# Four chained cross-attention blocks on eight cores: merged first loads, products ahead of the data, a new instruction order and 23 added products at 14 waits

## The chip, the cores and the metric

The kernel runs on the 8 cores of one Trainium2 chip. Each core takes 4 of the 32 batch entries, and no core waits for another. The metric is the device time in microseconds (us) of the slowest core. TensorE multiplies and transposes, VectorE and ScalarE work on its results, GpSimd does elementwise work, and SyncE issues every transfer.

## What is computed

Four blocks run one after the other on x of shape (32, 64, 256), with a context of shape (32, 64, 128). Cut to what matters here:

```
layer 0: m = ctx @ W_mem.T; a = softmax(x @ m.T / 16); c = a @ m
         x = rmsnorm(x + sigmoid([x, c] @ W_gate.T + b_gate) * c) * norm_w
layer 1: causal self-attention, 16 heads of 16, rotary, two experts chosen by token type
         cross-attention to ctx, 16 heads of 8
         gated MLP of width 688, both experts
layers 2, 3: layernorm; q = x @ Wq; k, v = ctx @ Wkv, 16 heads of 64; softmax with a media mask
         x = x + tanh(gate) * (attention @ Wo)
         x = x + tanh(gate) * (gelu(layernorm(x) @ W1) @ W2)
```

## The kernel before, in words

A core's 256 rows are two tiles of 128 rows, tile 0 and tile 1 (the argument `g`). Every step is a small function per tile and often per half `c` of the heads. The program is four long lists of calls, one each for TensorE, ScalarE, VectorE and GpSimd, written out by hand; each engine goes through its own list strictly in order. Functions of the same name in several lists are the parts of one step: `m_s(3, 0, 1)` on TensorE computes layer 3's scores of tile 0, half 1; on VectorE it takes the row maxima; on ScalarE it does the exponentials; `m_p` on VectorE normalises; `m_pT` transposes on TensorE and is copied out by ScalarE; `m_pv` multiplies by the values. Half 1 is exponentiated by ScalarE head by head in eight pieces (`BY_HEAD`, `exps`, L917), half 0 in one piece (L922).

Results of TensorE go to eight banks of PSUM. The table `BANK_USES` says which use follows which in each bank; `fill` (L279) makes TensorE wait until the earlier uses of a bank have been read, and semaphores `filled` and `drained` per bank count along. A step's own data waits come after that.

The products of layers 2 and 3 that make keys and values from the context (`m_k`, `m_v`, 16 calls of eight products or so) depend only on loads. They stand between the dependent steps in TensorE's list and cover waits there.

Weights of the MLP of layer 1 and of most of layers 2 and 3 are used as two 16-bit halves: `w_high` on VectorE or ScalarE (L1409, L842) makes the upper half of a chunk of 512 columns, `w_low` on GpSimd (L1639) the rest, and one product becomes three (`mm3`, L351).

SyncE's list (L317 to L343) issues ten small loads (L319), then thirteen weight parts (L327). Layer 2's last weights overwrite the space of layer 3's keys-and-values weights, so it waits until all eight `m_k(3, ...)`, `m_v(3, ...)` results are filled, and only then issues them (L335). Then it waits for both `down` results of layer 1 and issues layer 3's other four parts (L341) into the space of layer 1's weights:

```
for g in range(NT):
    for c in range(2):
        for use in (f"k{c}.3", f"v{c}.3"):
            n, v, _, _ = counts[use, g]
            sp.wait_ge(filled[n], v)
```

At the start, `l0_memory` needs the context and W_mem, `l0_scores` needs x transposed, the constants, and `bf_masks`, a bf16 copy of four masks that ScalarE makes from the constants (`setup_masks`). `l0_gate_x` needs the gate weights and the bias row, which is part of `params`. GpSimd clears two value buffers of each tile (`setup_zeros`, L1615) after its first two reciprocal roots.

Of the kernel before, what the change touches and what calls it, by code (L numbers as in the profile page):

```python
# [140 lines left out]
def build_program(nc, A, out):  # L141
    ctx = ExitStack()
    with ctx:
# [25 lines left out]
        bf_masks = sb("bf_masks", [P, C_ROPE], BF16)  # L169
# [15 lines left out]
        xT_all, cT_all = sb("xT", [P, KD, NT * P]), sb("cT", [P, NT * P])  # L185
# [36 lines left out]
        gate0 = [t[:, D:2 * D] for t in e[0]]  # L222
        act1 = [[e[0][g][:, 0:D], e[0][g][:, D:2 * D], e[1][g][:, 0:D]] for g in range(NT)]
# [90 lines left out]
        def _(sp):  # L314
            for to, name, src in ((cT_all[:], "cT", "ctx_T"), (w0[:, 0:W0_GATE], "w0_mem", "w0_mem"), (cst[:], "cst", "constants"),
# [1476 lines left out]
```

## Time and profile before

| | |
|---|---|
| median of 3 runs | 196.4 us (196.3 to 196.92) |
| the profiled execution | 196.44 us |
| its span, first to last instruction on the slowest core (core 2) | 194.7 us |
| spans of the eight cores | 189.6 to 194.7 us |
| TensorE busy | 173.0 us (89%) |
| ScalarE, VectorE, GpSimd busy | 112.6, 105.5, 75.6 us |
| share of TensorE in the chain that ended last | 67% |
| TensorE's granted clock, mean by core | 0.939 to 0.964 |
| TensorE instructions | 2030 products, 2030 weight loads |

The 1.7 us between the profiled execution and its span lie before and after the instructions. TensorE's busy time includes the time that a product takes longer at the lower clock. A clock of 1.00 is 2.4 GHz, of 0.50 is 1.2 GHz. Of the 21.7 us in which TensorE is idle, 3.8 are before the first product and some 2.7 after the last.

### The profile page before, as it was taken

Reading aid. Unit: us, or ns where it says so; the run is one execution under the profiler, and the core shown is the slowest. Engines: PE = TensorE matmul, PEld = TensorE weight load, DVE = VectorE, ACT = ScalarE, POOL = GpSimd, SP = SyncE. Lnnn points to the kernel's source line nnn. Section 1 sums busy time; section 2 is a strip of 40 time slices with the busy share of each in tenths; the row PEclk is TensorE's granted clock in tenths of the full one; section 3 lists DMA queues with packets and bytes.
Section 4 is the critical chain, followed back from the end, with each engine's and each line's share of the span. In section 5 each row is a group of like instructions: output and inputs, shape, how many; then the busy total and the mean of one; then the engine's idle time right before and its main releaser. Section 6 shows DMA issues by size and latency. Waiting matters only on the chain.

```text
span 194.7 us, 5108 instructions; the slowest of 8 cores (189.6 to 194.7 us)
## 1 busy us (share of the span) xinstructions
PE 173.0 (89%) x2030; PEld 135.8 (70%) x2030; DVE 105.5 (54%) x238; ACT 112.6 (58%) x334; POOL 75.6 (39%) x88
## 2 busy tenths in 40 slices
PE   2899999999999889999999969788899885997894
PEld 2677677765837469947958849578788665886793
DVE  0212957977748564845554644447545648426532
ACT  2413364648797883751545847668875398456640
POOL 0001620811698587666006208029754300423300
PEclk9969999999999969999999995599999999589999
DMA  7899999996000000000000899400000000000001
GB/s 123 255 339 320 337 341 344 314 342 242 3 0 0 3 0 3 2 2 3 3 2 0 268 276 338 202 3 0 3 2 3 3 0 3 0 3 0 3 0 56
DMA packets 4263, 20.17 MB, mean 104 GB/s; under 512 B 720, under 2 KB 1808, under 8 KB 2320
## 3 DMA queue, kind: packets, MB, share of 16 engines
q1 hardware_dynamic: 4240, 19.85, 31.5%
q8 instruction: 16, 0.26, 0.6%
q14 instruction: 7, 0.06, 0.1%
HBM read 19.59 MB, written 0.26 MB: 102 GB/s over the span
## 4 chain that ended last, share of the span: by engine, by line
PE 67%; ACT 10%; DVE 8%; issue 8%; POOL 4%; DMA 1%; SPq 0%; ACTq 0%; DVEq 0%; POOLq 0%
PE bank_B L351 18%; PE bank_D L351 13%; PE bank_A L351 11%; ACT bank_B L917 4%; PE bank_C L351 3%; PE bank_B L631 2%; PE bank_B L442 2%; POOL wA L1639 2%; PE bank_D L649 2%; PE bank_B L473 2%; PE bank_A L649 2%; PE bank_B L649 2%; ACT pT L1003 1%; DVE bank_A L1292 1%; DMA w<-in_w_mem 1%
## 5 line engine op out<-in xcount | busy, mean ns | idle before, releaser
L1639 POOL TENSOR_TENSOR wA<-wA 128x512 f16<-128x512 f32 x34 | 39.4, 1174 | 37.8 <-ACT wA L842 28.7
L1639 POOL TENSOR_TENSOR wB<-wB 128x512 f16<-128x512 f32 x16 | 18.6, 1174 | 1.4 <-ACT wB L842 1.4
L1610 POOL TENSOR_TENSOR stats<-stats,neghalf 128x1 f32<-128x1 f32 x8 | 4.5, 558 | 31.5 <-ACT pT L858 31.5
L1645 POOL TENSOR_TENSOR stats<-stats,neghalf 128x1 f32<-128x1 f32 x8 | 4.4, 551 | 29.0 <-DVE stats L1229 29.0
L351 PEld LDWEIGHTS bank_D<-k,wA 128*128 128x128 f16 x192 | 10.9, 98 | 0.7 <-issue 0.5
L842 ACT ACTIVATE wA<-wA 128x512 f16<-128x512 f32 x16 | 9.6, 624 | 3.2 <-DMA wA<-in_w 2.7
L351 PE MATMUL bank_D<-k,wA 128*128 128x128 f16 x192 | 11.4, 219 | 0.0
L1409 DVE CAST wA<-wA 128x512 f16<-128x512 f32 x18 | 10.1, 580 | 2.4 <-POOL wA L1639 2.4
L842 ACT ACTIVATE wB<-wB 128x512 f16<-128x512 f32 x16 | 9.9, 634 | 0.0
L917 ACT ACTIVATE bank_C<-bank_C,mx 128x64 f32<-128x64 f32 x32 | 9.4, 311 | 0.1
L351 PE MATMUL bank_B<-wA,at 128*128 128x256 f16 (+1 forms) x52 | 8.1, 301 | 0.8 <-DVE at L1452 0.8
L351 PE MATMUL bank_B<-wA,k 128*128 128x512 f16 x36 | 8.6, 379 | 0.0
L649 PE MATMUL bank_D<-pT,vm 64*64 64x64 f32 x128 | 5.9, 258 | 2.1 <-ACT pT L842 2.1
L917 ACT ACTIVATE bank_B<-bank_B,mx 128x64 f32<-128x64 f32 x24 | 7.0, 300 | 0.9 <-DVE mx L1335 0.9
L917 ACT ACTIVATION_READ_ACCUMULATOR bank_C<-bank_C,mx 128x1 f32 x32 | 7.4, 231 | 0.0
L351 PE MATMUL bank_D<-wB,at 128*128 128x256 f16 x48 | 7.4, 315 | 0.0
L351 PEld LDWEIGHTS bank_B<-wA,at 128*128 128x128 f16 (+1 forms) x52 | 5.1, 104 | 3.3 <-issue 1.1
L649 PEld LDWEIGHTS bank_D<-pT,vm 64*64 64x64 f32 x128 | 5.4, 170 | 2.3 <-ACT pT L842 2.3
L351 PE MATMUL bank_D<-wA,at 128*128 128x256 f16 x48 | 6.5, 297 | 0.0
L1292 DVE SCALAR_TENSOR_TENSOR bank_A<-e,bank_A 128x256 f32<-128x256 f32 x2 | 3.1, 1528 | 6.4 <-ACT e L908 6.4
L351 PEld LDWEIGHTS bank_D<-wB,at 128*128 128x128 f16 x48 | 5.3, 113 | 1.5 <-issue 0.2
L303 POOL TENSOR_TENSOR k<-kcT,cst 128x1024 f32<-128x1024 f32 x2 | 3.8, 1906 | 6.1 <-ACT vc L842 6.1
(308 smaller groups left out, 456.2 us busy)
## 6 DMA issues: line engine op xcount, KB each, us to landing
wA<-in_w SPq DMA_DIRECT2D x7, 1024.0 KB, 17.3
wB<-in_w SPq DMA_DIRECT2D x6, 1024.0 KB, 23.2
wA<-in_w SPq DMA_DIRECT2D x2, 1536.0 KB, 20.6
wA<-in_w SPq DMA_DIRECT2D x1, 768.0 KB, 17.5
w<-in_w_gate SPq DMA_DIRECT2D x1, 512.0 KB, 6.5
par<-in_params SPq DMA_DIRECT2D x1, 269.0 KB, 7.1
xT<-in_x_T SPq DMA_DIRECT2D x1, 256.0 KB, 4.9
x<-in_x_rows SPq DMA_DIRECT2D x1, 256.0 KB, 7.4
```

The costliest lines, as they stand in the source:

```text
L351: last = nc.tensor.matmul(out_ap, lhsT, rhs, start=start and i == 0, stop=stop and i == len(terms) - 1)
L442: last = nc.tensor.matmul(ps[of_sequence(a), b * P:(b + 1) * P], y_all[g][:, i, k, of_sequence(b)], w, start=i + k == 0, stop=i + k == KD)
L473: last = nc.tensor.transpose(ps[:, j * P:(j + 1) * P], e[c][g][:, j * P:(j + 1) * P], ident)
L631: last = nc.tensor.matmul(ps[of_sequence(b), r * S:(r + 1) * S], Q[g][own, r, of_sequence(b)], KMt[n][g][own, r, b, :], start=False, stop= ...
L649: last = nc.tensor.matmul(ps[of_sequence(a), at:at + S], VMt[n][g][own, b, j, a, :], PT[a][g][own, at:at + S], start=True, stop=True)
L842: return nc.scalar.activation(dst, src, ACT.Copy)
L917: last = nc.scalar.activation(ps[:, own], ps[:, own], ACT.Exp, bias=mx[c][g][:, 0, h:h + 1], accum_out=mx[c][g][:, 1, h:h + 1])
L1292: nc.vector.scalar_tensor_tensor(ps[:, D:2 * D], gate0[g], 1.0, ps[:, D:2 * D], ALU.add, ALU.mult).then_inc(s0[g]["gated"], 1)
L1409: nc.vector.tensor_copy(split_parts(n, i)[0], loaded_chunk(n, i)).then_inc(s_high[n], 1)
L1610: nc.gpsimd.tensor_tensor(stats[g][:, 9:10], stats[g][:, 6:7], neghalf[:], ALU.pow).then_inc(sems["r"], 1)
L1639: nc.gpsimd.tensor_tensor(lo, loaded_chunk(n, i), hi, ALU.subtract).then_inc(s_split[n], 1)
L1645: nc.gpsimd.tensor_tensor(stats[g][:, 9:10], stats[g][:, 8:9], neghalf[:], ALU.pow).then_inc(sM[g]["r"], 1)
```

## The change

**First loads.** The context and W_mem are one transfer, `first`; x transposed goes ahead of the constants; the constants are 398 columns and not 494, because the four masks come as bf16 pairs inside them and `bf_masks` is a view of them, so ScalarE's `setup_masks` goes; the bias row is a load of its own of 1 KB, and `params` has 256 columns fewer and goes behind the rows of x. There are ten small loads as before.

```diff
-            for to, name, src in ((cT_all[:], "cT", "ctx_T"), (w0[:, 0:W0_GATE], "w0_mem", "w0_mem"), (cst[:], "cst", "constants"),
-                                  (xT_all[:], "xT", "x_T"), (w0[:, W0_GATE:], "w0_gate", "w0_gate"), (par[:], "par", "params"),
-                                  (x_all[:, :, 0:D], "x", "x_rows"), (tok[:], "tok", "tok"), (pos_i[:], "pos", "pos"),
+            for to, name, src in ((w0[:, 0:W0_GATE], "cT", "first"), (xT_all[:], "xT", "x_T"), (cst[:], "cst", "constants"),
+                                  (w0[:, W0_GATE:], "w0_gate", "w0_gate"), (bias_row[:], "bias", "bias"), (x_all[:, :, 0:D], "x", "x_rows"),
+                                  (par[:], "par", "params"), (tok[:], "tok", "tok"), (pos_i[:], "pos", "pos"),
...
-        bf_masks = sb("bf_masks", [P, C_ROPE], BF16)
+        bf_masks = cst[:, C_MASKS:C_ROPE].bitcast(BF16)
```

**Products ahead of the data.** VectorE first fills 256 columns with ones, and TensorE multiplies them as 512 bf16 columns six times into the bank of `mem`, before `l0_memory(0)`. GpSimd's `setup_zeros` moves to the head of its list.

```diff
+            def warm_up():
+
+                pe.wait_ge(s_set["warm"], 1)
+                for _ in range(WARM):
+                    nc.tensor.matmul(bank[counts["mem", 0][0]][:], warm_tile[:, 0:P], warm_tile[:], start=True, stop=True)
...
+            def setup_warm():
+                nc.vector.memset(e[1][1][:, 0:D], 1.0).then_inc(s_set["warm"], 1)
```

**Products of constants at waits.** `fill` issues up to three products of 448 bf16 columns of the masks, after the wait for the bank and ahead of the step's waits for data: 23 in all, before 14 steps.

```diff
+FILLER = {("s", 1): 2, ("c0", 1): 2, ("q1.2", 0): 1, ("q0.2", 0): 2, ("t1.2", 1): 3, ("wo.2", 1): 1, ("s0.3", 0): 1,
+          ("s1.3", 1): 2, ("t1.3", 0): 1, ("pv1.3", 0): 1, ("t1.3", 1): 2, ("t0.3", 1): 1, ("pv1.3", 1): 3,
+          ("x2T.3", 1): 1}
...
                 pe.wait_ge(drained[n], before)
+            for _ in range(FILLER.get((use, g), 0)):
+                nc.tensor.matmul(bank[n][:, 0:FILL_N], bf_masks[:, M_ID:M_ID + P], bf_masks[:, 0:FILL_N], start=True, stop=True)
```

**New orders and banks.** All four lists are permuted and `BANK_USES` is rewritten. On TensorE most key and value products of layers 2 and 3 come at other places. The core of it:

```diff
             l1_pT(0, 1)
+            l1_pT(0, 0)
+            m_v(2, 1, 0)
...
+            l1_cpv(0, 0)
+            l1_cpv(0, 1)
             l1_x2T(1)
-            l1_cpv(0, 1)
-            l1_cpv(0, 0)
+            l1_cd(0)
             l1_cq(1)
-            l1_cd(0)
-            l1_cs(1, 0)
+            m_v(3, 1, 1)
             l1_cs(1, 1)
             l1_x3T(0)
-            m_k(3, 0, 0)
-            m_v(3, 1, 1)
+            l1_cs(1, 0)
             l1_gu(0, 0)
...
+            l1_x3T(1)
             l1_down(0, 1)
-            l1_x3T(1)
-            m_v(3, 1, 0)
-            l1_down(0, 2)
+            m_k(3, 0, 1)
             l1_gu(1, 0)
...
             m_q(2, 0, 0)
-            m_k(3, 0, 1)
             m_xT(2, 1)
...
             m_s(2, 1, 0)
+            m_pv(2, 0, 1)
             m_pv(2, 0, 0)
-            m_pv(2, 0, 1)
+            m_pT(2, 1, 1)
             m_wo(2, 0, 0)
             m_pT(2, 1, 0)
             m_wo(2, 0, 1)
-            m_pT(2, 1, 1)
             m_pv(2, 1, 0)
...
+            m_s(3, 0, 1)
             m_s(3, 0, 0)
-            m_s(3, 0, 1)
             m_q(3, 1, 0)
             m_q(3, 1, 1)
+            m_pT(3, 0, 1)
             m_s(3, 1, 1)
             m_pT(3, 0, 0)
             m_s(3, 1, 0)
-            m_pT(3, 0, 1)
             m_pv(3, 0, 0)
+            m_pv(3, 0, 1)
             m_pT(3, 1, 1)
```

On ScalarE, around layers 2 and 3 (the lines after `m_xT(2, 1)`, and after `m_pT(3, 0, 1)`):

```diff
             m_xT(2, 1)
-            w_high(2, 10)
+            w_high(3, 0)
+            w_high(3, 1)
             m_s(2, 0, 1)
+            m_q(2, 1, 1)
             m_s(2, 0, 0)
-            m_q(2, 1, 1)
             m_q(2, 1, 0)
-            w_high(2, 11)
             m_pT(2, 0, 1)
-            w_high(2, 12)
-            w_high(3, 0)
             m_pT(2, 0, 0)
-            m_k(3, 0, 1)
-            w_high(3, 1)
-            w_high(3, 2)
+            m_s(2, 1, 1)
...
+            m_s(3, 0, 1)
+            m_q(3, 1, 0)
             m_s(3, 0, 0)
-            m_q(3, 1, 0)
             m_q(3, 1, 1)
-            m_s(3, 0, 1)
+            m_pT(3, 0, 1)
+            w_high(3, 11)
+            m_pT(3, 0, 0)
             m_s(3, 1, 1)
-            m_pT(3, 0, 1)
-            m_pT(3, 0, 0)
+            m_pv(3, 0, 0)
             m_s(3, 1, 0)
```

VectorE's list moves `setup_const` and `setup_pos` forward and `w_high(1, ...)` between other steps; GpSimd's has `l1_cspread(1)` early and three more `w_low` ahead of `l1_rsqrt(1, 1)`.

## Rows read from the trace of the kernel before

**Rows 1.** Spans and mean granted TensorE clock, two of the eight cores:

```profile
core 2: 194.7 us, clock 0.939
...
core 4: 189.6 us, clock 0.964
```

**Rows 2.** Timeline of core 2, 3.8 to 10.2 us: start us, us, engine, line, operation:

```profile
3.79 1.20 PE L351 MATMUL bank_A<-cT,w 128*128 128x128 f32 x4 [3.79 <-DMA w<-in_w_mem]
...
5.74 0.58 ACT L842 ACTIVATE bf_masks<-cst 128x448 bf16<-128x448 f32 x1 [3.73 <-DMA cst<-in_constants]
...
7.34 0.31 PE L351 MATMUL bank_A<-bf_masks 128*128 128x128 bf16 x1
...
10.16 0.30 PE L385 MATMUL bank_A<-cst,e 128*128 128x128 f32 x1 [1.12 <-DVE e L1284]
```

**Rows 3.** DMA issues of core 2: KB each, median us to landing:

```profile
xT<-in_x_T SPq DMA_DIRECT2D x1, 256.0 KB, 4.9
...
cst<-in_constants SPq DMA_DIRECT2D x1, 247.0 KB, 4.1
```

**Rows 4.** Windows of core 2: busy per engine, then clock, DMA share and GB/s, half-clock stretches:

```profile
11.40:14.80 3.40, 3.40 (x13) 2.80 (x12) 0.00 (x0) 0.28 (x1) 0.00 (x0) 0.53 1.00 323
69.40:72.80 3.40, 3.40 (x18) 2.56 (x16) 2.11 (x5) 2.98 (x18) 2.63 (x3) 0.52 0.00 0
117.00:127.20 10.20, 8.82 (x114) 7.69 (x111) 4.91 (x9) 6.52 (x25) 4.49 (x4) 0.50 0.68 251
164.90:171.70 6.80, 6.80 (x73) 5.68 (x70) 2.72 (x5) 3.77 (x8) 2.27 (x2) 0.51 0.00 0
```

**Rows 5.** The same windows view of core 2, by stages:

```profile
0.00:24.00 24.00, 18.69 (x98) 14.19 (x99) 7.53 (x27) 7.77 (x20) 3.92 (x11) 0.93 0.91 274
24.00:105.00 81.00, 78.72 (x839) 57.42 (x839) 52.88 (x117) 49.44 (x166) 40.00 (x42) 0.98 0.29 98
105.00:132.00 27.00, 22.29 (x355) 18.59 (x353) 13.20 (x26) 17.90 (x59) 9.55 (x11) 0.81 0.59 196
150.00:178.00 28.00, 23.68 (x382) 19.71 (x380) 14.41 (x28) 17.55 (x55) 7.92 (x10) 0.88 0.01 2
```

**Rows 6.** Timeline of core 2, 20.9 to 22.6 us, VectorE and GpSimd:

```profile
20.99 2.56 DVE L1248 TENSOR_SCALAR pT<-pT,cst 64x128 f32<-64x128 f32 x1
21.14 1.41 POOL L1615 MEMSET vc<- 128x768 f32 x2
```

**Rows 7.** Timeline of core 2, TensorE, the wait for x3T of tile 0:

```profile
68.94 0.83 PE L419 MATMUL bank_D<-cst,pT 128*128 128x128 f32 x4 [1.52 <-ACT pT L879]
```

**Rows 8.** Timeline of core 2, TensorE, end of layer 1 into layer 2:

```profile
99.09 2.75 PE L351 MATMUL bank_B<-wA,k 128*128 128x512 f16 x12
...
104.36 1.11 PE L351 MATMUL bank_A<-cT,wB 128*128 128x128 f32 x8
```

**Rows 9.** Timeline of core 2, TensorE, layer 2 attention:

```profile
115.08 0.97 PE L631 MATMUL bank_A<-km,k 64*64 64x64 f32 x25 [1.47 <-issue]
...
123.01 0.47 PE L649 MATMUL bank_A<-pT,vm 64*64 64x64 f32 x2 [1.38 <-issue]
...
129.72 0.97 PE L649 MATMUL bank_A<-pT,vm 64*64 64x64 f32 x26 [0.78 <-ACT pT L842]
```

**Rows 10.** Timeline of core 1, TensorE, the same place:

```profile
121.46 0.47 PE L649 MATMUL bank_A<-pT,vm 64*64 64x64 f32 x2 [3.71 <-issue]
```

**Rows 11.** Timeline of core 2, ScalarE in layer 2 attention:

```profile
116.68 0.63 ACT L842 ACTIVATE wA<-wA 128x512 f16<-128x512 f32 x1 [2.65 <-DMA wA<-in_w]
```

**Rows 12.** Timeline of core 2, DMA queue of SyncE:

```profile
105.60 0.33 SPq L335 DMA_DIRECT2D wB<-in_w  x1
106.03 3.33 SPq L341 DMA_DIRECT2D wA<-in_w  x4
```

**Rows 13.** DMA issues of core 2 between 98 and 126 us, KB each, us to landing:

```profile
wB<-in_w SPq DMA_DIRECT2D x1, 1024.0 KB, 6.4
```

**Rows 14.** Timeline of core 2, TensorE, layer 3 attention:

```profile
164.43 1.69 PE L649 MATMUL bank_D<-pT,vm 64*64 64x64 f32 x32 [2.08 <-ACT pT L842]
```

More of the change, by code:

```diff
@@ L816, in _ @@
             m_s(3, 1, 0)
-            m_pT(3, 0, 1)
             m_pv(3, 0, 0)
+            m_pv(3, 0, 1)
             m_pT(3, 1, 1)
-            m_pv(3, 0, 1)
+            m_wo(3, 0, 0)
             m_pT(3, 1, 0)
-            m_wo(3, 0, 0)
             m_wo(3, 0, 1)
@@ L1050, in _ @@
             l1_squares(0, 0)
+            l1_rows(0, 0)
             l0_tanh(1)
-            l1_rows(0, 0)
             l0_squares(1)
             m_v(2, 1, 1)
-            l1_ckv(1)
             l1_squares(1, 0)
+            m_k(2, 1, 1)
+            m_v(2, 0, 0)
             l1_rows(1, 0)
+            l1_ckv(0)
             l1_qT(0)
+            m_v(2, 0, 1)
+            l1_s(0, 1)
+            m_k(2, 1, 0)
+            l1_s(0, 0)
+            l1_pT(0, 1)
             l1_v(0)
-            m_k(2, 1, 1)
-            l1_ckv(0)
-            l1_s(0, 0)
-            l1_s(0, 1)
             l1_pT(0, 0)
+            l1_qT(1)
+            l1_pv(0, 1)
+            m_k(2, 0, 1)
             l1_pv(0, 0)
-            l1_qT(1)
-            m_v(2, 0, 1)
-            m_v(2, 0, 0)
-            l1_pT(0, 1)
-            l1_s(1, 0)
-            l1_pv(0, 1)
+            m_v(2, 1, 0)
             l1_s(1, 1)
+            w_high(2, 0)
+            w_high(2, 1)
             l1_squares(0, 1)
-            l1_pT(1, 0)
             l1_rows(0, 1)
             l1_v(1)
+            l1_s(1, 0)
             l1_x2T(0)
             l1_pT(1, 1)
-            l1_pv(1, 0)
-            l1_cq(0)
-            m_k(2, 0, 0)
-            m_k(2, 1, 0)
-            m_k(2, 0, 1)
-            w_high(2, 0)
-            w_high(2, 1)
-            l1_pv(1, 1)
+            l1_cq(0)
+            w_high(2, 2)
+            l1_pv(1, 1)
+            m_k(3, 0, 0)
+            l1_pT(1, 0)
+            w_high(2, 3)
+            l1_cs(0, 0)
+            l1_pv(1, 0)
             l1_cs(0, 1)
-            l1_cs(0, 0)
-            w_high(2, 2)
+            m_k(3, 1, 1)
+            w_high(2, 4)
+            l1_cpT(0, 0)
             l1_squares(1, 1)
@@ L1092, in _ @@
             l1_rows(1, 1)
-            m_v(3, 0, 0)
-            l1_cpT(0, 0)
+            l1_cpv(0, 0)
+            l1_cpv(0, 1)
             l1_x2T(1)
-            l1_cpv(0, 1)
-            l1_cpv(0, 0)
-            m_v(3, 0, 1)
+            m_k(3, 1, 0)
+            l1_squares(0, 2)
             l1_cq(1)
-            m_v(2, 1, 0)
-            l1_squares(0, 2)
-            w_high(2, 3)
+            m_k(2, 0, 0)
             l1_rows(0, 2)
-            l1_cs(1, 0)
             l1_x3T(0)
             l1_cs(1, 1)
-            w_high(2, 4)
+            l1_cs(1, 0)
@@ L1108, in _ @@
+            w_high(2, 5)
             l1_cpT(1, 1)
             l1_tanh(0, 0)
-            m_v(3, 1, 1)
+            w_high(2, 6)
+            l1_h(0, 0)
             l1_cpT(1, 0)
-            l1_h(0, 0)
+            l1_cpv(1, 1)
             l1_tanh(0, 1)
-            l1_cpv(1, 1)
-            w_high(2, 5)
-            m_k(3, 1, 1)
             l1_cpv(1, 0)
+            m_v(3, 1, 0)
+            l1_squares(1, 2)
+            w_high(2, 7)
             l1_h(0, 1)
-            w_high(2, 6)
-            l1_squares(1, 2)
+            l1_rows(1, 2)
@@ L1158, in _ @@
             m_pv(2, 0, 1)
-            m_s(2, 1, 1)
+            w_high(3, 2)
+            w_high(2, 14)
+            m_v(3, 0, 0)
+            m_pT(2, 1, 1)
+            w_high(3, 3)
             m_pT(2, 1, 0)
-            w_high(3, 3)
-            m_pT(2, 1, 1)
-            w_high(2, 13)
-            w_high(2, 14)
+            w_high(2, 15)
             m_pv(2, 1, 0)
+            w_high(3, 4)
+            m_pv(2, 1, 1)
             m_rows(2, 0, 1)
-            m_pv(2, 1, 1)
-            m_k(3, 0, 0)
-            w_high(3, 4)
+            w_high(3, 5)
+            w_high(3, 6)
             m_x2T(2, 0)
-            w_high(2, 15)
             m_gelu(2, 0, 0)
@@ L1174, in _ @@
             m_gelu(2, 0, 1)
-            w_high(3, 5)
+            m_k(3, 0, 1)
             m_x2T(2, 1)
-            w_high(3, 6)
+            m_v(3, 0, 1)
             w_high(3, 7)
@@ L1184, in _ @@
             w_high(3, 9)
+            m_q(3, 0, 0)
+            m_rows(3, 1, 0)
+            m_q(3, 0, 1)
+            m_xT(3, 1)
             w_high(3, 10)
-            m_q(3, 0, 1)
-            m_rows(3, 1, 0)
-            m_q(3, 0, 0)
-            m_xT(3, 1)
+            m_s(3, 0, 1)
+            m_q(3, 1, 0)
             m_s(3, 0, 0)
-            m_q(3, 1, 0)
             m_q(3, 1, 1)
-            m_s(3, 0, 1)
+            m_pT(3, 0, 1)
+            w_high(3, 11)
+            m_pT(3, 0, 0)
             m_s(3, 1, 1)
-            m_pT(3, 0, 1)
-            m_pT(3, 0, 0)
+            m_pv(3, 0, 0)
             m_s(3, 1, 0)
-            m_pv(3, 0, 0)
-            w_high(3, 11)
             w_high(3, 12)
             m_pv(3, 0, 1)
+            m_pT(3, 1, 1)
             m_pT(3, 1, 0)
-            m_pT(3, 1, 1)
             w_high(3, 13)
+            m_pv(3, 1, 0)
             w_high(3, 14)
-            m_pv(3, 1, 0)
             m_rows(3, 0, 1)
@@ L1657, in _ @@
             w_low(1, 2)
-            l1_rsqrt(0, 1)
+            l1_cspread(0)
             w_low(1, 3)
@@ L1663, in _ @@
             w_low(2, 0)
+            l1_rsqrt(0, 1)
             w_low(2, 1)
-            l1_cspread(1)
             w_low(1, 7)
+            w_low(1, 8)
+            w_low(2, 2)
+            w_low(2, 3)
+            w_low(1, 9)
             l1_rsqrt(1, 1)
-            w_low(1, 8)
-            w_low(1, 9)
+            w_low(1, 10)
             l1_rsqrt(0, 2)
-            w_low(2, 2)
-            w_low(1, 10)
-            w_low(2, 3)
+            w_low(2, 4)
             w_low(1, 11)
-            w_low(2, 4)
             w_low(1, 12)
@@ L1715, in _ @@
             w_low(3, 14)
+            w_low(3, 15)
             m_rsqrt(3, 1, 1)
-            w_low(3, 15)
 def qkv_order(w):
@@ L1765 @@
     rows = lambda v: np.broadcast_to(v.reshape(1, -1), (P, v.size))
-    params = np.concatenate(vecs + [rows(A["L0_xattn_norm_w"]), rows(A["L0_xattn_b_gate"])] + [rows(A[g]) for g in GATES], 1)
-    shared = {"constants": constants(), "params": params}
+    params = np.concatenate(vecs + [rows(A["L0_xattn_norm_w"])] + [rows(A[g]) for g in GATES], 1)
+    shared = {"constants": constants(), "params": params, "bias": A["L0_xattn_b_gate"].reshape(1, D)}
     for n in range(4):
```

270 lines of the change are left out of this document (141 added, 129 removed), and 49 rows, old and new, of the table BANK_USES.

## The prediction

> **What bounds the kernel now.** I read the spans of the cores first [rows 1]: core 2 needs 194.7 us at a mean granted clock of 0.939, core 4 needs 189.6 at 0.964. The clock time missing is (1 - 0.939) x 194.7 = 11.9 us on core 2 and (1 - 0.964) x 189.6 = 6.8 on core 4, so the whole difference of the spans, 5.1 us, is clock: TensorE is the bound, and its pace is what varies between cores. The windows by stage come next [rows 5]: from 24 to 105 us TensorE is busy 78.7 of 81 us, but in 0 to 24 it is idle for 5.3 us, in 105 to 132 for 4.7 and in 150 to 178 for 4.3. The windows at the lower level [rows 4] show the four stretches where core 2 ran at about 0.5, that is 1.2 GHz: 3.4, 3.4, 10.2 and 6.8 us, with 22.4 us of busy time in them. At 2.4 GHz that work takes half, so 11.2 us is the most that a steady clock gives back. Last come the waits ahead of those stretches: 1.12 us for the softmax of layer 0 [rows 2], 1.52 us for x3T of tile 0 [rows 7], 1.47 and 1.38 us in the middle of a run of equal products with the releaser "issue" [rows 9], 2.08 us for the copy of layer 3's transposed probabilities [rows 14]. Each of the four falls of the clock came within 2.5 us after one of them. The sum below is made on core 2 against its span and the execution's own 196.44 us, 0.04 above the median.
>
> **First loads and the six products.** Until its clock rises, TensorE is slow at the start too, though the record shows 1.00 there: four products of 128 columns take 1.20 us [rows 2] where eight take 1.11 later [rows 8]. The first product starts at 3.79, when W_mem lands. The merged load moves the same 256 KB with one issue; I take no gain for it (0 to 0.5). The first scores start at 7.34. They need x transposed, which was issued at 2.1 and took 4.9 us [rows 3] to about 7.0, behind 503 KB. Now it has 256 KB ahead of it, and the constants (4.1 us before, now third, with 48 KB fewer) land last of the two at about 6.9: 0.4 us earlier. ScalarE's mask copy of 0.58 [rows 2] goes from ahead of the copy of `mem`, inside that 0.4. Six products of 512 columns at the low pace cost about 0.4 each (twice the 0.22 of [rows 8], where twelve took 2.75), 2.6 us; begun near 0.9 us they end near 3.5, before the first load, so they cost nothing. If the clock has risen by the scores, those and the transposes gain 0.3, and the stretch at 11.4, all busy, gives 1.7. Sum of the start: 2.4 us; bounds 0.4 and 3.9 (with half of the `mem` products at the full pace).
>
> **From 24 to 105 us** the orders can gain only the 2.3 us of idle time and the clock. `setup_zeros` moves to the front: at 20.99 a VectorE operation took 2.56 us beside GpSimd's clears [rows 6], and the fused rows of tile 1 queued behind it. TensorE had other products then, so I take 0.5 of it (0 to 2). x3T of tile 0 now has `l1_cq`, a value product and one score step between it and `l1_cd(0)`, some 2.6 us where there were 2.1: 0.5 off the wait of 1.52. The stretch at 69.4 was worth 1.7; with a wait of 1.0 it may or may not come, half is 0.85. Against this, `m_k(3, 0, 1)`, 1.11 us at 104.36 [rows 8], no longer covers the wait for `m_xT(2, 1)`, which starts at 105.5 as VectorE, GpSimd and ScalarE allow: 0.9 us more idle, in which the three products at q0.2 and q1.2 stand. Three more `w_low` ahead of `l1_rsqrt(1, 1)` fit in GpSimd's idle time (41 of these 81 us, [rows 5]). Sum: 0.95; bounds -1 and 4.
>
> **From 105 to 132 us.** The two stalls of 1.47 and 1.38 [rows 9] stand at the same instruction on the other cores, 3.71 us on core 1 [rows 10], while the second weight transfers run (issued from 105.6 on [rows 12]; a DMA share of 0.59 over these 27 us, 16 us in full [rows 5]); I read them as instruction fetches behind the weights. The queue waited at 105.60 for `m_k(3, 0, 1)` [rows 12]. That product now stands near 88, so layer 2's last megabyte moves in the gap and layer 3's four start at once after `down`, near 102, and are through near 115 on the old axis (five megabytes took the 16 us). The second stall, at the value products near 121, loses its cause; the first may stay. I take 1.8 of 2.85 (bounds -4.5, two stalls of 3.7, and 2.85). ScalarE stood 2.65 us on layer 3's first part [rows 11], with the copy of the probabilities behind it. Now `w_high(3, 0)` and `(3, 1)` stand ahead of the exponentials of `m_s(2, 0, 1)`: a first megabyte took 6.4 us to land [rows 13], from about 102.3 gives 108.7, and two copies of 0.6 follow, against exponentials that began at 108.5. They start 1.2 late (0 to 2.7), and behind them queue four more ScalarE steps for which TensorE waits. The stretch of 10.2 us held 8.8 busy, a price of 4.4; with the stall behind it gone I leave one stretch of 3.4: 2.7 back (0 to 4.4). `m_pT(2, 1, 1)` goes ahead of `m_wo(2, 0, 0)`, so the wait of 0.78 [rows 9] has a product over it: 0.7. Sum: 1.8 - 1.2 + 2.7 + 0.7 = 4.0.
>
> **From 150 to 178 us.** ScalarE copies both transposed probabilities of tile 0 before the eight-piece exponentials of tile 1, and not after: the wait of 2.08 [rows 14] moves to `m_pT(3, 1, 1)`, with 0.9 left. The first exponentials go ahead of the copies of `m_q(3, 1, 0)`, which makes `m_s(3, 1, 1)` about 1.3 later, inside that estimate. 1.2 us, and half of the stretch of 6.8, all busy: 1.7. Sum: 2.9 (bounds 0 and 4.6).
>
> **The 23 products** cost 448/512 of 0.22, 0.2 us each, 4.6 in all at 2.4 GHz and 9 at 1.2. They hide where TensorE would wait anyway. The softmax waits hold most; three in a row ahead of `m_pv(3, 1, 1)` have no wait of their own. I take 1.0 uncovered (0 to 4.6).
>
> **Sum** for core 2: 2.4 + 0.95 + 4.0 + 2.9 - 1.0 = 9.25 us off. The result is the slowest of eight; the luck of the clock differed by 5.1 us between cores, so I leave the slowest one stretch of 3.4 us more, 1.7. 196.44 - 9.25 + 1.7 = 188.9 us.
>
> **A rule against the fetch reading.** The rows show TensorE idle in the middle of a run with nothing to wait for. The Trainium skill (Runtime: NRT & Kernel Launch, Instruction fetch mechanics) says that crossing a block of instructions costs a step that is mostly hidden; here 1.4 to 3.7 us are not. By the rule the stalls would not be fetches and the 1.8 us would not come, 190.7 us; I keep the trace's reading, since the transfers were under way around both.
>
> **The rivals.** (1) The clock falls late in the kernel as before: the added products don't hold it. Then 2.7 and 1.7 are missing and so is the extra for the slowest core: 196.44 - 9.25 + 4.4 = 191.6 us. For it: the waits of layers 2 and 3 are only shortened, and the small 64-column products there are weak work; stretches of 6.8 to 10.2 us stood there. 0.22. (2) No core falls at all: 1.7, 1.7 and 0.85 more, 184.7 us. 0.12. (3) The ones of the warm tile are written late: VectorE's memset starts beside GpSimd's clears, as the 2.56 us operation did [rows 6]. The six products then run from 3.3 to 5.9 and the first load waits 2.1 us: 191.0. The Trainium skill (SBUF: State Buffer, SBUF: two separate sides) has VectorE and GpSimd share a port pair as an exclusive lock, whoever starts first; the row agrees that one held the other. 0.05. (4) Slower: the 23 products are not at waits. Place: TensorE's queue in layers 2 and 3; if the data are there when it arrives, each delays the step, 4.6 us at 0.2 and about 5.8 with a quarter of them at the half pace, while no clock comes back. The moves alone are worth some 3.3 us (0.7 at the start, 0.5 + 0.5 - 0.9, 1.8 - 1.2 + 0.7, 1.2), so it decides from 3.3 us uncovered: 196.4 - 3.3 + 5.8 = 198.9. Against it, 14.3 us are idle in three stages. 0.10. (5) The parts cancel, 196.4: 0.06.
>
> **How the numbers follow.** My case has 0.45 at 188.9. Rivals 1 to 3 are faster too: 0.84 in all. A measurement of this kernel tells 0.3%, 0.6 us, from no change; rival 5 mostly lies within (0.04), 0.12 is slower. The range from 184.7 to 194.2 takes in cases 1 to 3 and the bounds of the two largest unknowns, the fetch stalls and ScalarE's wait; some 0.16 lies above and 0.04 below.
>
> **What would show it.** Right: products of 128 columns near 0.14 us from 5 or 6 us on and no half stretch before 20 us; the last operand wait of 2.56 us on VectorE gone; the second transfers over near 112; no "issue" wait above 1 us in the value products; mean clocks of 0.96 or more; `m_pv(3, 0, 0)` some 1.4 us closer to `m_xT(3, 1)`. Wrong: clocks as before with added products in the half stretches (rival 1), a first `mem` product after 5 us (rival 3), products of constants directly followed by their step without a wait (rival 4), or ScalarE idle for several us ahead of the first `w_high(3, 0)`.

## The result, and the profile after

| | before | after |
|---|---|---|
| median | 196.66 us (4 runs) | 190.22 us (4 runs) |
| ratio, with its 95% interval | | 0.9644 (0.9603 to 0.9685) |
| the profiled execution, its span | 196.44, 194.7 (core 2) | 189.87, 187.8 (core 5) |
| TensorE busy on that core | 173.0 | 173.1 |
| TensorE idle on that core | 21.7 | 14.7 |

The change took 6.4 us off by the medians and 7.0 by the ratio; 188.9 was forecast, in a range from 184.7 to 194.2. Some executions are slower at a lower granted clock on one die: the medians, here and below, count them, the ratios and their intervals don't. The spans and clocks of the cores, as in [rows 1]:

```profile
core 1: 185.3 us, clock 1.000
...
core 4: 186.2 us, clock 0.991
core 5: 187.8 us, clock 0.973
core 6: 184.5 us, clock 0.991
```

The mean clocks are 0.972 to 1.000, where they were 0.939 to 0.964. Now the start on core 5, against [rows 2], first TensorE, then VectorE and GpSimd:

```profile
1.18 2.74 PE L383 MATMUL bank_A<-e 128*128 128x512 bf16 x6 [1.18 <-DVE e L1252]
3.76 2.16 PE L371 MATMUL bank_A<-w 128*128 128x128 f32 x12
7.35 0.23 PE L371 MATMUL bank_A<-cst 128*128 128x128 bf16 x1 [1.42 <-DMA cst<-in_constants]
...
7.92 0.54 PE L304 MATMUL bank_B<-cst 128*128 128x448 bf16 x2
...
9.82 0.30 PE L409 MATMUL bank_A<-cst,e 128*128 128x128 f32 x1 [0.81 <-DVE e L1307]
```

```profile
0.85 0.27 DVE L1252 MEMSET e<- 128x256 f32 x1 [0.85 <-PEq L1811]
...
12.10 0.28 DVE L1271 TENSOR_SCALAR pT<-pT,cst 64x128 f32<-64x128 f32 x1
```

```profile
0.72 1.41 POOL L1640 MEMSET vc<- 128x768 f32 x2 [0.29 <-POOLq L1811]
```

The issues of x transposed and of the constants, at 1.15 and 1.62 us (KB each, us to landing, against [rows 3]):

```profile
xT<-in_x_T SPq DMA_DIRECT2D x1, 256.0 KB, 2.9
...
cst<-in_constants SPq DMA_DIRECT2D x1, 199.0 KB, 5.7
```

The products of `mem` run at the full pace, and finish sooner only to wait: the scores start at 7.35 us, where they started at 7.34. The ones of the warm tile took 0.27 us beside GpSimd's clears, and the operation that took 2.56 us in [rows 6] takes 0.28. Core 5 by stages, as in [rows 5], its one stretch at the lower clock last, as in [rows 4]:

```profile
0.00:24.00 24.00, 20.59 (x126) 14.44 (x127) 7.43 (x32) 9.26 (x28) 6.37 (x14) 1.00 0.89 261
24.00:102.00 78.00, 76.20 (x814) 54.76 (x813) 51.03 (x112) 49.02 (x161) 41.47 (x42) 1.00 0.36 121
102.00:127.00 25.00, 22.68 (x362) 18.66 (x361) 12.63 (x25) 15.85 (x54) 8.25 (x10) 0.80 0.53 157
...
144.00:172.00 28.00, 26.47 (x440) 21.18 (x438) 16.34 (x34) 18.97 (x59) 10.74 (x12) 1.00 0.01 2
112.80:123.10 10.30, 10.30 (x134) 8.29 (x131) 5.66 (x10) 6.78 (x25) 1.63 (x2) 0.52 0.24 87
```

Of four stretches one is left, and the stages that waited 5.3, 4.7 and 4.3 us now wait 3.4, 2.3 and 1.5. Little of that is waiting saved: the six products before the first load take 2.74 us, the 23 at 0.2 each 4.6, and these 7.3 us are about the whole 7.0 by which TensorE's idle time fell. The waits for x3T of tile 0 and, at 103 us, for `m_xT(2, 1)` are these, with `m_k(3, 0, 1)` gone from ahead of the second:

```profile
67.87 0.63 PE L443 MATMUL bank_B<-cst,pT 128*128 128x128 f32 x4 [0.32 <-ACT pT L900]
...
70.43 2.84 PE L371 MATMUL bank_B<-k,wA 128*128 128x128 f16 x48 [0.55 <-DVE k L1407]
...
103.24 0.41 PE L443 MATMUL bank_C<-cst,pT 128*128 128x128 f32 x2 [0.44 <-ACT pT L1024]
...
103.94 0.38 PE L650 MATMUL bank_B<-media_bias,cst 128*128 128x512 bf16 x1 [0.29 <-issue]
```

The first row of layer 2's attention that matters is TensorE's, the second ScalarE's and the third SyncE's queue, against [rows 9, 11, 12]:

```profile
111.05 0.63 PE L497 MATMUL bank_B<-cst,e 128*128 128x128 f32 x4 [1.48 <-DVE e L1374]
```

```profile
106.43 1.15 ACT L867 ACTIVATE wA<-wA 128x512 f16<-128x512 f32 x2 [1.59 <-DMA wA<-in_w]
107.49 0.27 ACT L938 ACTIVATE bank_B<-bank_B,mx 128x64 f32<-128x64 f32 x1
```

```profile
86.16 0.33 SPq L355 DMA_DIRECT2D wB<-in_w  x1
99.63 2.47 SPq L361 DMA_DIRECT2D wA<-in_w  x4
```

ScalarE stands 1.59 us on the first part of layer 3's weights and copies it for 1.15 before it begins the exponentials; TensorE then waits 1.48 for the probabilities, and its clock falls some 2 us after that, for 10.2 us. Cores 3 and 7 have the same pair (waits of 1.54 and 1.59, 10.2 us). Where the hold was shorter, the stall without a releaser came instead, in the value products, as here on core 6:

```profile
113.21 0.62 PE L673 MATMUL bank_C<-pT,vm 64*64 64x64 f32 x13
115.33 0.67 PE L673 MATMUL bank_C<-pT,vm 64*64 64x64 f32 x14 [1.51 <-issue]
```

Cores 0, 2, 4 and 6 stall there for 1.81, 2.06, 2.36 and 1.51 us, and each then has one stretch of 3.4; core 1 stalls 0.86 and has none. Layer 3, against [rows 14]:

```profile
155.28 0.66 PE L497 MATMUL bank_D<-cst,e 128*128 128x128 f32 x4 [1.04 <-DVE e L1374]
155.77 0.54 PE L304 MATMUL bank_B<-cst 128*128 128x448 bf16 x2
...
160.36 0.36 PE L304 MATMUL bank_A<-cst 128*128 128x448 bf16 x1
160.65 1.15 PE L673 MATMUL bank_A<-pT,vm 64*64 64x64 f32 x32
```

The wait of 2.08 is gone, the longest left is 1.04, and no core falls between 150 us and its last products. L304 is the products of constants.

**Where the time went.** A stretch at the lower clock costs half of the busy time in it, as the work would take half as long at the full pace. For each core I took this price from its span, from windows of 1 us over the whole span:

| means over the eight cores, us | span | price of the clock | the rest |
|---|---|---|---|
| before | 192.9 | 8.9 | 184.0 |
| after | 186.4 | 2.7 | 183.7 |

On average the moves, the loads and both kinds of added products together changed the rest by 0.3 us, and the clock gave 6.1. On the slowest cores, 2 before and 5 after, it was 0.8 and 6.1. That is rough, since a product at the lower pace also covers waits. Which part of the change brought the clock back is for the experiments.

### The profile page after: what moved, and what is told of

Same layout as the page of the kernel before. It is cut to its first block, busy times and chain, and to the rows that moved or that the text cites. A ratio compares the mean times of both kernels' runs of the same rounds, so it can differ in the third digit from the quotient of the medians.

```text
span 187.8 us, 5159 instructions; the slowest of 8 cores (184.5 to 187.8 us)
## 1 busy us (share of the span) xinstructions
PE 173.1 (92%) x2059; PEld 132.1 (70%) x2059; DVE 103.2 (55%) x239; ACT 112.1 (60%) x333; POOL 75.6 (40%) x88
## 4 chain that ended last, share of the span: by engine, by line
PE 67%; ACT 10%; DMA 7%; issue 6%; DVE 5%; POOL 4%; SPq 0%; DVEq 0%; ACTq 0%; POOLq 0%
PE bank_B L371 15%; PE bank_C L371 13%; PE bank_A L371 11%; DMA wA<-in_w 4%; PE bank_D L371 3%; DMA cst<-in_constants 3%; PE bank_B L655 3%; PE bank_C L673 2%; ACT bank_B L938 2%; POOL wA L1664 2%; PE bank_A L489 2%; PE bank_A L673 1%; PE bank_A L497 1%; PE bank_C L497 1%; ACT pT L1024 1%
## 5 line engine op out<-in xcount | busy, mean ns | idle before, releaser
L938 ACT ACTIVATE bank_B<-bank_B,mx 128x64 f32<-128x64 f32 x48 | 14.0, 300 | 1.5 <-DVE mx L1359 1.5
L371 PEld LDWEIGHTS bank_B<-k,wA 128*128 128x128 f16 x240 | 13.7, 98 | 1.7 <-DVE k L1407 1.4
L371 PE MATMUL bank_B<-k,wA 128*128 128x128 f16 x240 | 14.1, 219 | 0.6 <-DVE k L1407 0.6
L371 PE MATMUL bank_C<-wA,at 128*128 128x256 f16 (+1 forms) x76 | 10.9, 291 | 0.1
L938 ACT ACTIVATION_READ_ACCUMULATOR bank_B<-bank_B,mx 128x1 f32 x48 | 10.6, 220 | 0.0
L371 PEld LDWEIGHTS bank_C<-wA,at 128*128 128x128 f16 (+1 forms) x76 | 7.3, 102 | 2.0 <-issue 0.8
L371 PE MATMUL bank_C<-y,wA 128*128 128x128 f16 x120 | 7.4, 219 | 0.5 <-DVE y L1447 0.5
L371 PEld LDWEIGHTS bank_C<-y,wA 128*128 128x128 f16 x120 | 6.8, 98 | 1.1 <-DVE y L1447 1.0
L371 PE MATMUL bank_C<-wB,at 128*128 128x256 f16 x48 | 7.1, 307 | 0.0
L655 PE MATMUL bank_B<-km,k 64*64 64x64 f32 x160 | 6.6, 240 | 0.0
```

The lines of the kernel that those rows point to most:

```text
L371: last = nc.tensor.matmul(out_ap, lhsT, rhs, start=start and i == 0, stop=stop and i == len(terms) - 1)
L655: last = nc.tensor.matmul(ps[of_sequence(b), r * S:(r + 1) * S], Q[g][own, r, of_sequence(b)], KMt[n][g][own, r, b, :], start=False, stop= ...
L938: last = nc.scalar.activation(ps[:, own], ps[:, own], ACT.Exp, bias=mx[c][g][:, 0, h:h + 1], accum_out=mx[c][g][:, 1, h:h + 1])
```

## The experiments

All ratios are against the kernel before on the same chip: e0, e1, e3 and e4 ran on one chip, e2, e5, e6 and e8 on a second, e7, e9 and e10 on a third. The price of the clock and the rest are means over the cores of each profiled execution.

| run | median us | ratio (95%) | price of the clock | the rest |
|---|---|---|---|---|
| e0_after | 190.35 | 0.9692 (0.9639 to 0.9745) | 1.7 | 183.7 |
| e1_no_added | 193.78 | 0.9826 (0.9769 to 0.9884) | 6.6 | 182.1 |
| e2_no_warm | 190.49 | 0.9695 (0.9654 to 0.9736) | 1.5 | 185.1 |
| e3_whigh_back | 189.14 | 0.9610 (0.9569 to 0.9651) | 1.8 | 183.9 |
| e4_later_parts | 187.03 | 0.9491 (0.9443 to 0.9540) | 0.2 | 183.5 |
| e5_mk_back | 191.41 | 0.9736 (0.9698 to 0.9774) | 2.0 | 184.4 |
| e6_start_alone | 196.25 | 0.9932 (0.9888 to 0.9977) | 7.6 | 183.1 |
| e7_zeros_first | 193.48 | 0.9844 (0.9795 to 0.9892) | 6.7 | 183.1 |
| e8_both | 186.39 | 0.9475 (0.9438 to 0.9513) | 0.0 | 182.9 |
| e9_both_no_added | 190.07 | 0.9656 (0.9610 to 0.9703) | 4.0 | 182.8 |
| e10_before_later | 195.02 | 0.9869 (0.9821 to 0.9918) | 6.9 | 182.7 |

**The kernel after, again.** 

> The changed kernel again, beside the three below on one chip. Expected 0.964 of the kernel before, near 189.7 us, with one stretch at half clock of 3.4 to 10.2 us per core between 112 and 124 us and none elsewhere, ScalarE waiting 0.4 to 1.7 us on the transfer ahead of the first upper half of layer 3, and a stall with releaser issue in the value products of layer 2 on some cores.

190.35 us. The cores that fall differ from the first time (0 and 2 for 10.2 us, 6 and 7 for 3.4), the two places don't.

**Without the 23 products.**

```diff
-FILLER = {("s", 1): 2, ("c0", 1): 2, ("q1.2", 0): 1, ("q0.2", 0): 2, ("t1.2", 1): 3, ("wo.2", 1): 1, ("s0.3", 0): 1,
-          ("s1.3", 1): 2, ("t1.3", 0): 1, ("pv1.3", 0): 1, ("t1.3", 1): 2, ("t0.3", 1): 1, ("pv1.3", 1): 3,
-          ("x2T.3", 1): 1}
+FILLER = {}
```

> The changed kernel without the 23 products of constants, all else kept. Theory A (the products hold the clock): the waits of layers 2 and 3 (1.0 us before layer 3's first probabilities, 1.5 us before layer 2's) are then followed by half stretches again, in 99 to 125 us longer than the 3.4 to 10.2 us of the changed kernel and one of 3.4 to 6.8 us after 150 us; each 3.4 us costs 1.7, so 192 to 195 us. Theory B (the new order shortened the waits and the clock holds without them): no stretch after 150 us, 0 to 1 us faster than the changed kernel, 188.9 to 189.7 us.

3.4 us slower than the kernel after by the medians, 2.6 by the ratios, whose intervals don't touch. All eight cores have 6.8 us or more at the lower clock again: six near 70 us, and seven in a stretch that begins between 105 and 116. After 150 us only cores 4 and 5 fall, fewer than theory A had. Core 5, the slowest, falls behind these three waits, each a little longer than in the kernel after:

```profile
71.08 4.42 PE L369 MATMUL bank_B<-k,wA 128*128 128x128 f16 x48 [0.92 <-DVE k L1405]
...
113.64 0.63 PE L495 MATMUL bank_B<-cst,e 128*128 128x128 f32 x4 [1.86 <-DVE e L1372]
...
157.66 0.63 PE L495 MATMUL bank_D<-cst,e 128*128 128x128 f32 x4 [1.50 <-DVE e L1372]
```

The rest is 1.6 us shorter than with the products, so they are not all hidden, and the price of the clock 5 us higher in the mean: what they buy is the clock, and more than they cost.

**Without the six products.**

```diff
-            warm_up()
```

> The changed kernel without the six products ahead of the first load. Theory A (they bring the clock up early): the products of the first step take the low pace again (128 columns near 0.27 us and not 0.14), the first transposes come 0.5 to 1 us later, and after the softmax wait of layer 0 the clock may fall near 11 us for 3.4 us; 0.7 to 2.5 us slower than the changed kernel, 190.5 to 192.5. Rival (the first scores wait for the constants anyway, until 7.3 us): the slow products fit into that wait, and the time is within 0.5 us of the changed kernel.

The same time as the kernel after, within both intervals. Core 6, the slowest:

```profile
3.70 3.79 PE L371 MATMUL bank_A<-w 128*128 128x128 f32 x12 [3.70 <-DMA w<-in_first]
7.28 0.31 PE L371 MATMUL bank_A<-cst 128*128 128x128 bf16 x1
...
10.12 0.30 PE L409 MATMUL bank_A<-cst,e 128*128 128x128 f32 x1 [0.81 <-DVE e L1306]
```

The `mem` products take 3.79 us in place of 2.16, and nothing waits for them, since the constants arrive at 7.3 either way. 0.3 us remains at the first transpose. No core has a stretch near 11 us here either, so the six products are not what removed it.

**ScalarE's two copies back behind the exponentials.**

```diff
-            w_high(3, 0)
-            w_high(3, 1)
             m_s(2, 0, 1)
...
             m_pT(2, 0, 1)
+            w_high(3, 0)
+            w_high(3, 1)
```

> The changed kernel with ScalarE's first two upper halves of layer 3 put back from ahead of layer 2's first exponentials to behind the first copy of transposed probabilities. Theory A (ScalarE's wait for the transfer is passed on): its wait of up to 1.7 us goes, the exponentials start 1.2 to 2.7 us earlier, TensorE's wait of 1.3 to 1.6 us before the first transposes of layer 2 falls to 0.2, the half stretch of 10.2 us that follows on three cores shrinks; 1.5 to 3.5 us faster, 186.5 to 188.5. Rival (TensorE is held by the fetch stall just behind and takes the time there): stall grows by what the wait shrinks, within 0.5 us of the changed kernel.

189.14, 1.2 us faster by the medians and 1.6 by the ratios; the intervals overlap a little, but all six of its times lie below the median of the kernel after. The wait for the probabilities is down to 0.23 us and no core falls at 113, but now all eight stall in the value products, for 1.2 to 2.6 us, and all fall for 3.4 behind it. So the hold of ScalarE was real, and its removal exposed the other wait.

**Three transfers later.** SyncE issues layer 3's second to fourth part only when layer 2's first values of tile 0 are filled.

```diff
-            for (a, z), done in zip(WM_PARTS[1:], s_wm[1][1:]):
+            for i, ((a, z), done) in enumerate(zip(WM_PARTS[1:], s_wm[1][1:])):
+                if i == 1:
+                    n, v, _, _ = counts["pv0.2", 0]
+                    sp.wait_ge(filled[n], v)
```

> The changed kernel, but SyncE issues layer 3's second to fourth weight parts only when layer 2's first value products of tile 0 are filled, near 117 us, so that only one part moves in 102 to 108 us. Theory A (the stall with releaser issue is an instruction fetch behind the weight transfers): the stall of 0.9 to 2.4 us in the value products goes on all cores and with it the half stretch of 3.4 us on those cores; 0.5 to 2 us faster. Rival (the stall is not a matter of transfers): it stays at the same instruction with the same 1 to 2 us, and the time is within 0.5 us.

187.03, 3.3 us faster by the medians and 4.0 by the ratios, more than either theory had. Core 3, the slowest, in the order TensorE, ScalarE, SyncE's queue:

```profile
111.13 0.63 PE L500 MATMUL bank_B<-cst,e 128*128 128x128 f32 x4 [0.52 <-DVE e L1377]
...
115.75 0.98 PE L676 MATMUL bank_C<-pT,vm 64*64 64x64 f32 x27
```

```profile
106.51 1.15 ACT L870 ACTIVATE wA<-wA 128x512 f16<-128x512 f32 x2 [0.65 <-DMA wA<-in_w]
```

```profile
100.66 17.56 SPq L364 DMA_DIRECT2D wA<-in_w  x4
```

The value products run through on every core. The first part, now alone on its way, also lands sooner, and ScalarE's wait falls to 0.65: one edit took away the stall and most of this wait, which fits that it gave more than was put on the stall. Seven cores have a clock of 0.999 or 1.000.

What stalled can be read in the DMA view of half a microsecond, because the page has a queue of its own for instructions (16 packets, 0.26 MB, so 16 KB each). Core 6 of the kernel after, 113.0 to 113.5 us, 2.3 us ahead of its late product:

```profile
q8 instruction: 1, 0.02, 11.5%
q1 hardware_dynamic: 6, 0.01, 4.4%
```

Core 1 of the kernel before, 118.0 to 118.5 us, in the stall of 3.71 us of [rows 10]:

```profile
q1 hardware_dynamic: 15, 0.12, 93.9%
q8 instruction: 1, 0.02, 21.8%
```

The last column is a share of 16 engines, so these packets took 0.115 x 16 x 0.5 = 0.9 and 0.218 x 16 x 0.5 = 1.7 us. The second passes amid the weights (93.9% of the engines' time), the first just as they end, for the DMA share of core 6 runs out like this (the last three values are clock, DMA share and GB/s):

```profile
112.00:112.50 0.50, 0.50 (x31) 0.50 (x27) 0.00 (x0) 0.50 (x6) 0.00 (x0) 1.00 0.62 213
112.50:113.00 0.50, 0.50 (x30) 0.50 (x24) 0.29 (x1) 0.50 (x5) 0.00 (x0) 1.00 0.36 148
```

On the five cores of the kernel after that stall, the packet starts 2.2 to 2.4 us ahead of the late product; on the eight of the kernel before it is 2.2 to 2.5, and 3.0 on core 1, where the packet took 1.7. Where the packet starts 3.1 us or more ahead of that product, nothing waits: so on cores 3, 5 and 7 of the kernel after, and on all eight of this run (L676, the second of the rows above; 3.2 to 4.2 us).

The place of the stall says more. Counted from the start of the program, the late product is TensorE's 1190th on every core that stalls in the value products, in the kernel after and in e1, e2, e3, e5, e6 and e7 alike (the 1189th in the kernel before, where the stall at the keys is the 1065th on all four cores that have it). Counted in the step it moves: in the kernel after it is the 51st value product of tile 0; in e2, without the six products 100 us earlier, the 57th; in e1, without the seven products of constants that stand ahead of this place, the 58th. A wait for data or for a bank would stay with its step. So the stall belongs to TensorE's instruction stream, and it goes on all eight cores when the weights are not under way. That much is shown; the profile doesn't say which engine a packet is for, so that this very packet is the one waited for is read. The Trainium skill (Runtime: NRT & Kernel Launch, Instruction fetch mechanics) has blocks of this size, fetched while the current one runs, at a cost that is mostly hidden. The size agrees. Hidden it is at this place in the runs without the weights, while with them 0.9 to 3.7 us were open on five cores after and seven before. Not every packet beside the weights costs something: the ones between 104 and 110 us of the kernel after pass amid them, and only on core 1 does TensorE stand idle 2.3 us behind one, for 0.90.

**The keys of layer 3 back where they were.** First TensorE's list, then ScalarE's, which gets its old order for these copies (they are taken out ahead of `m_pT(2, 0, 1)`):

```diff
-            m_k(3, 0, 1)
...
             m_q(2, 0, 0)
+            m_k(3, 0, 1)
```

```diff
             m_pT(2, 0, 1)
+            w_high(2, 12)
+            w_high(3, 0)
...
+            w_high(3, 1)
+            w_high(2, 13)
```

> The changed kernel with the last key product of layer 3 put back behind layer 2's queries, so that SyncE issues layer 2's last weights near 101 us and not near 87; the four upper halves that need the late parts stand behind ScalarE's first copy of probabilities. Theory A (the early issue took a megabyte out of the crowded stretch): the transfers last until about 118 us and the stalls with releaser issue in layer 2 add up to more than the 1 to 2.6 us of the kernel with the upper halves put back alone, ScalarE waits 1 to 3 us for layer 3's first part; 1 to 3 us slower than that kernel, 190 to 192. Rival (the key product covers 0.4 us of TensorE's wait there and takes none elsewhere): the same time within 0.5 us.

191.41. Its neighbour is e3, which has the two copies of layer 3 at nearly the same place and the early keys: by the ratios 0.9736 - 0.9610 = 0.0126 of 196.8, 2.5 us slower; they ran on different chips, but the intervals are apart. The last megabyte of layer 2 is late again, everything behind it too, and ScalarE stands on it. On core 6:

```profile
117.42 0.63 ACT L867 ACTIVATE wA<-wA 128x512 f16<-128x512 f32 x1 [3.45 <-DMA wA<-in_w]
```

TensorE waits 2.46 us there for the copy behind it. Freeing the transfer early was worth more than the cover that the product gave.

**The start alone.** The kernel before with the new loads, the mask view and the six products, which is the first and second part of the change without GpSimd's move; its own orders and banks, no products of constants.

```diff
-            for to, name, src in ((cT_all[:], "cT", "ctx_T"), (w0[:, 0:W0_GATE], "w0_mem", "w0_mem"), (cst[:], "cst", "constants"),
+            for to, name, src in ((w0[:, 0:W0_GATE], "cT", "first"), (xT_all[:], "xT", "x_T"), (cst[:], "cst", "constants"),
...
+            warm_up()
             l0_memory(0)
```

> The kernel before with the new first loads, the mask view and the six products alone: old orders, old banks, no products of constants. Prediction's terms: 0.7 us at the start without the clock, 1.7 more on cores that lose their half stretch near 11 us; 1 to 2.4 us faster than before, 194.2 to 195.6. Rival: what is gained at the start shifts the waits of layers 2 and 3 against the clock and is lost there, within 0.5 us of the kernel before.

196.25, and 1.3 us faster by the ratio. Six cores have a stretch of 3.4 between 10 and 16 us all the same. VectorE waits as before:

```profile
19.36 2.56 DVE L1268 TENSOR_SCALAR pT<-pT,cst 64x128 f32<-64x128 f32 x1
19.62 2.62 DVE L1312 SCALAR_TENSOR_TENSOR bank_A<-e,bank_A 128x256 f32<-128x256 f32 x1
```

**The clears first, on top of that.**

```diff
+            setup_zeros()
             l0_rsqrt(0)
...
-            setup_zeros()
```

> The kernel with the start alone, and GpSimd's clears moved to the head of its list. The VectorE operations of 2.56 and 2.63 us near 21 us become 0.3 and 0.4. Prediction's term: 0.5 us, up to 2. Rival: TensorE has other products there, nothing is gained; within 0.5 us of the start alone, 0.993 of the kernel before.

193.48. Both operations shrink, on core 4:

```profile
20.78 0.28 DVE L1268 TENSOR_SCALAR pT<-pT,cst 64x128 f32<-64x128 f32 x1
20.98 0.41 DVE L1312 SCALAR_TENSOR_TENSOR bank_A<-e,bank_A 128x256 f32<-128x256 f32 x1
```

By the ratios 0.9932 - 0.9844, 1.7 us, but the two ran on different chips and their intervals touch. Its profile has one core with a stretch near 11 us instead of six, and the rest is the same 183.1: what was gained shows as clock, and whether the clears caused that stays open.

**Both repairs.** e3 and e4 together.

> The changed kernel with both edits: layer 3's parts two to four issued once layer 2's first value products are filled, and the two upper halves behind the first copy of probabilities. If the two waits are separate costs, 0.3 to 1 us faster than with the later parts alone, 186.0 to 186.7. Rival: with one part alone in transfer, ScalarE's wait there is only 0.65 us and TensorE's behind it 0.5, so the exchange gives nothing, 186.7 to 187.3.

186.39, the lowest median. Every core has a clock of 1.000, and the slowest needs 183.4 us:

```profile
core 3: 183.4 us, clock 1.000
...
core 6: 182.4 us, clock 1.000
```

By the ratios 0.9475 and 0.9491 its lead over e4 is within their intervals.

**Both repairs without the 23 products.** `FILLER = {}` in e8.

> The kernel with both edits (later parts, upper halves put back), without the 23 products of constants. With both the clock was at 1.00 on all eight cores. Theory A (the clock still needs the products where waits of 0.8 to 1.5 us remain): half stretches come back near 70 us and after 155 us, 2 to 5 us slower than with them, 188.5 to 191.5. Rival (the stalls of the weight transfers caused the falls, and the products are no longer needed): clocks of 0.99 or more, 185.5 to 186.5.

190.07, 0.0181 of 196.9 or 3.6 us slower than e8 by the ratios, on another chip. The rest differs by 0.1 us, the price of the clock by 4.0: with the waits this short the products cost next to nothing and still hold the clock. Six cores fall near 11 us, and all eight somewhere.

**Later transfers in the kernel before.** e4's edit alone, on the old order.

> The kernel before with one edit alone: layer 3's parts two to four issued once layer 2's first value products are filled. Theory A (the stalls of 1.4 to 3.7 us in layer 2 are fetches behind the transfers): two megabytes still move from 108 to 115, so the first stall may stay, the second, in the value products near 121, goes, with part of the half stretch after it: 1.5 to 4 us faster than before, 192.7 to 195. Rival (the old order's waits alone bring the clock down there): the stall goes but the stretches stay, under 1 us faster.

195.02, 0.0131 or 2.6 us faster. No core stalls in the value products; cores 5 and 7 still do at the keys, for 0.93 and 0.32 us. All eight cores still fall in layer 3, for 6.8 or 10.2 us, behind the wait of 2.0 us that [rows 14] shows.

## Why the prediction was right, and where it was not

The forecast was 1.3 us below the result, with the right sign and bound: TensorE, and its clock. By its own terms it is right for partly other reasons, and that it came so near is in part luck. Its 9.25 us were 6.95 of clock (1.7 + 0.85 + 2.7 + 1.7) and 2.3 of everything else, less 1.7 of clock for the slowest core, so 5.25 and 2.3. Measured were 6.1 of clock, and 0.3 of everything else (0.8 on the slowest cores): the clock was put too low and the rest too high, and the two errors partly cancel.

**The start.** 0.4 us earlier scores: didn't come. The step that failed is that the last of the two operands lands earlier. x transposed does (4.1 us), but the constants land only at 7.3: 48 KB smaller and issued behind it, their transfer takes 5.7 us, where it took 4.1 before. 0.3 from faster products: 0.34, and e2 confirms it (10.12 against 9.82). The stretch at 11.4 went, as the term of 1.7 had it, but not through the six products: e2 lacks them and has no such stretch. In the seven runs with the products of constants (the kernel after among them) 3 of 56 cores have one; in the two runs of the new order without them 6 of 16, but all six in e9 and none in e1, which has the same start. The two products before the scores of tile 1, at 7.92 us, are the likeliest cause; they were not tried alone, and the cause of this stretch stays open. Rival 3 was wrong: VectorE's memset ran in 0.27 us beside GpSimd's. The Trainium skill (SBUF — State Buffer, SBUF: two separate sides) has the lock taken, on VectorE's side, by an operation in a two-port mode, or by one with two SBUF inputs when GpSimd's reads SBUF too. A memset has no input, and the row, which shows no wait for the lock, fits that.

**24 to 105 us.** The wait for x3T went from 1.52 to 0.32 + 0.55 (67.87 and 70.43 us); 0.5 was forecast, 0.65 came. The wait that `m_k(3, 0, 1)` no longer covers was 0.44 + 0.29 us; 0.9 was forecast. The stretch at 69.4, put at half, went on all cores, and came back without the products on six of eight in e1. In the kernel before all eight cores have the same wait of 1.52 here and four fall, so half was a fair price for one core. The clears were put at 0.5 with bounds 0 and 2; e7 gives 1.7 with the reservation above.

**105 to 132 us.** The transfers moved as worked out, to 86.2 and 99.6 us. The rows were read too widely: of the two stalls only the one in the value products stands on all eight cores of the kernel before (0.58 to 3.71 us), the one at the keys on four (0.38 to 1.47 on cores 0, 2, 5 and 6). ScalarE's hold was put at a start 1.2 late, and without it e3 is 1.2 to 1.6 faster. But the forecast did not follow that hold to the clock: the 1.48 us of wait that it made had a stretch of 10.2 behind it on three cores, the longest of the kernel. The stall in the value products was to vanish with its cause; that is the step that failed. It lost its neighbour at the keys and stayed at 0.9 to 2.4 us on five cores, since the four transfers ended only near 113 to 117 us, and the value products, which had moved forward too, were due just then. On these five cores the two stalls took 2.7 us in the mean before and 1.7 after: 1.0 of the 1.8 came. The other three waited for the probabilities in its place. Moving them on purpose (e4) gave what the reordering alone did not. The reading of those stalls as fetches behind the weights stood: e4 takes them away by moving the transfers, and their place goes by the count of instructions. The 190.7 us that the rule of the Trainium skill would have given are nearer to 190.2 than my 188.9, but not for its reason, that the stalls are something else. `m_pT(2, 1, 1)` ahead of `m_wo(2, 0, 0)` did take the wait of 0.78.

**150 to 178 us.** The wait of 2.08 became 1.04 at the first transpose of tile 0 and nothing behind it, and 0.9 was forecast at another place. `m_pv(3, 0, 0)` starts 11.6 us behind `m_xT(3, 1)`, where it started 13.2: 1.6 closer, and 1.4 was forecast. The stretch, put at half, went on all cores: 3.4 us and not 1.7. Order and products share that. With the old order all eight cores fall there in each of before, e6, e7 and e10; with the new order and no products 2 of 16 (e1, e9); with both, none of 56.

**The 23 products** were put at 1.0 uncovered. The rest grows by 1.6 in the mean with them between e1 and e0 and by 0.1 between e9 and e8, and they buy 4 to 5 of clock. Rival 1, that they don't hold it, had 0.22; in the kernel after they hold it everywhere but in layer 2's attention. Rival 2, no falls at all, was worked out at 184.7; e8, with the two causes gone, has none and needs 186.4, so that case had its other terms too high by 1.7.

## What to carry to other kernels

When TensorE is 90% busy and its clock falls behind waits, add the price of the clock up per core first: here twelve versions between 186.4 and 196.7 us all have 182 to 185 us without it. A few products of data that lie there anyway, in front of the waits, are cheap: they gave 2.6 to 3.6 us, about as much as all the moves and loads together (e1 against before, 2.9 by the medians and 3.4 by the ratio). Shortening waits is not enough by itself: three cores of eight still lost 10 us of full clock behind one wait of 1.5 us. A gap with the releaser "issue" beside large transfers is best tested by moving the transfers, which costs four lines, and not by reordering the engine that stalls; count its products up to the gap in two versions of different order, and an equal count names the instruction stream.

## What was not expected of the hardware

Weight transfers, which TensorE did not wait for, left it idle for up to 3.7 us in a run of equal products. The place went by TensorE's own count of instructions (its 1190th product in seven kernels, of the old order and the new), with a packet of 16 KB of instructions 2.2 to 3.0 us ahead of it. The falls of the clock also stood out: in the kernel after they lasted 3.4 us behind the stalls of 1.5 to 2.4, and 10.2 behind the waits of about 1.5 at 111 us, the shorter ones. And behind the same wait some cores fall and some don't: in the kernel after again a stall of 1.54 us on core 4 had no fall behind it. What decides that, no run here tells.
